# The queries of a long convolution: x1 stored a second time in blocks, and turned by VectorE instead of TensorE and ScalarE

**Trace summary.** One profiled execution on the slowest core, in us unless ns is written; L12 is line 12 of the kernel. 1 busy time (PEld: TensorE's weight loads), 2 busy tenths in 40 slices (PEclk: granted clock), 3 DMA queues, 4 the chain that ended last, 5 costly groups with the idle time before them and its releaser, 6 DMA issues.

```text
span 549.4 us, 11955 instructions
## 1 busy us (share of the span) xinstructions
PE 519.1 (94%) x3798; PEld 395.0 (72%) x3798; DVE 387.6 (71%) x1153; ACT 414.9 (76%) x978; POOL 388.8 (71%) x449
## 2 busy tenths in 40 slices
PE   6799999999999899999999999999999999998991
PEld 5678888788776577677767776777677767755660
DVE  2877789998769567876787777777776877763223
ACT  3456774357998788788878987898689868868981
POOL 2686885974996399859976996799679849861231
PEclk9999999999999899999999999999999999999997
DMA  8700454223100630113012210311031101001001
GB/s 215 202 0 29 150 162 129 76 58 117 39 2 9 217 122 2 59 59 114 2 58 95 77 46 12 115 57 57 0 117 36 38 19 59 2 2 39 1 20 38
DMA packets 26594, 36.44 MB, mean 66 GB/s; under 512 B 4474, under 2 KB 13818, under 8 KB 26554
## 3 DMA queue, kind: packets, MB, share of 16 engines
q1 hardware_dynamic: 26554, 35.94, 21.4%
HBM read 27.46 MB, written 8.47 MB: 65 GB/s over the span
## 4 chain that ended last, share of the span: by engine, by line
PE 83%; DVE 5%; POOL 4%; ACT 3%; issue 3%; DMA 1%; POOLq 0%; SPq 0%; DVEq 0%
PE p_cv L142 7%; PE p_cv L144 7%; PE p_cv L143 7%; PE p_n L1282 6%; PE p_n L1283 6%; PE p_n L1284 6%; PE p_qk L1269 5%; PE p_qk L1271 5%; PE p_x L1269 5%; PE p_x L1271 5%; PE p_ct L100 4%; PE p_s L1271 4%; PE p_s L1269 4%; PE p_qk L891 3%; PE p_n L902 2%
## 5 line engine op out<-in xcount | busy, mean ns | idle before, releaser
L1123 ACT ACTIVATE p_qk<-p_qk,rescale 128x256 f32<-128x256 f32 x192 | 78.4, 451 | 26.1 <-PE p_qk L1271 25.7
L142 PE MATMUL p_cv<-kv_hi,toe 128*128 128x288 f16 x320 | 91.6, 286 | 0.1
L144 PE MATMUL p_cv<-kv_hi,toe 128*128 128x288 f16 x320 | 91.6, 286 | 0.0
L143 PE MATMUL p_cv<-kv_lo,toe 128*128 128x288 f16 x320 | 91.6, 286 | 0.0
L1091 POOL TENSOR_TENSOR h_lo<-w,h_hi 128x256 f16<-128x256 f32 x88 | 59.3, 681 | 38.9 <-ACT h_hi L1140 38.3
L301 POOL TENSOR_TENSOR shared<-shared 128x1024 f32<-128x1024 f32 x32 | 75.5, 2359 | 14.9 <-DVE shared L261 14.8
L1123 ACT ACTIVATE p_x<-p_x,rescale 128x256 f32<-128x256 f32 x192 | 78.8, 457 | 5.4 <-PE p_x L1271 4.7
L1269 PE MATMUL p_qk<-x_hi,wg_hi 128*128 128x256 f16 x256 | 63.3, 274 | 7.0 <-DVE x_lo L289 3.6
L227 DVE TENSOR_TENSOR kv_lo<-kv,kv_hi 128x1152 f16<-128x1152 f32 x32 | 60.4, 1887 | 11.4 <-ACT kv_hi L191 10.7
L1282 PE MATMUL p_n<-wd_hi,h_hi 128*128 128x512 f16 x176 | 67.3, 383 | 0.7 <-POOL h_lo L1091 0.7
L1283 PE MATMUL p_n<-wd_lo,h_hi 128*128 128x512 f16 x176 | 67.2, 382 | 0.0
(11 more groups left out here) (172 smaller groups left out, 1299.2 us busy)
## 6 DMA issues: line engine op xcount, KB each, us to landing
toe<-toeplitz_rows SPq DMA_DIRECT2D x16, 512.0 KB, 3.8
cnat<-in_ctx SPq DMA_DIRECT2D x16, 256.0 KB
xq<-x_rows SPq DMA_DIRECT2D x16, 256.0 KB
xr<-x_rows SPq DMA_DIRECT2D x16, 256.0 KB
out_x<-fin SPq DMA_DIRECT2D x16, 256.0 KB
ring<-in_x SPq DMA_DIRECT2D x6, 512.0 KB, 3.7
x_rows<-ring SPq DMA_DIRECT2D x6, 512.0 KB, 3.4
shared<-in_L_ffn_gate_up_packed SPq DMA_DIRECT2D x1, 704.0 KB, 7.0
```

What stands on the lines that cost most here:

```text
L142: nc.tensor.matmul(dst, hi, kh, start=(mb == 0), stop=False)
L143: nc.tensor.matmul(dst, hi, kl, start=False, stop=False)
L144: done = nc.tensor.matmul(dst, lo, kh, start=False, stop=(mb == lb))
L1123: done = nc.scalar.activation(sums, sums, ACT.Copy, scale=rescale[:, p - 1, part * GI + i:part * GI + i + 1])
```

**Timings so far.**

| what | value |
|---|---|
| time, median of 3 runs | 551.12 us (550.42 to 551.61) |
| the profiled execution's own time | 551.09 us |
| its span in the profile | 549.4 us |
| TensorE busy | 519.1 us, 94% |
| VectorE busy | 387.6 us, 71% |
| ScalarE busy | 414.9 us, 76% |
| GpSimd busy | 388.8 us, 71% |
| DMA packets | 26,594, of them 4,474 under 512 B; 36.44 MB |

**Reference program.**

```python
def attn(x):                      # linear attention with a memory, per batch
    ...
    return jnp.einsum('bsd,hd->bsh', output, w_o)

def xattn(k, v, q, ssm_kernel, D, head_dim=8):       # k = v = ctx, q = x1
    B, HD, L = k.shape                               # 8, 256, 512
    k_, v_, q_ = (a.reshape(B, H, head_dim, L) for a in (k, v, q))
    kv = jnp.einsum('bhil,bhjl->bijhl', k_, v_)
    y = irfft(rfft(kv, n=2 * L) * rfft(ssm_kernel, n=2 * L))[..., :L]
    out = y + kv * D[None, None, None, :, None]
    return jnp.einsum('bijhl,bhil->bjhl', out, q_)   # back to (B, HD, L)

def ffn(x):                       # weights packed in 4 bits, with scales
    h = silu(gate) * up
    ...
    return y / rms

x = layernorm(x + attn(x))        # x1, (8, 256, 512) float32
x = layernorm(x + xattn(ctx, ctx, x))
x = layernorm(x + ffn(x))
```

**Modification.** A slot of x1 is now stored twice: in rows as before, and by eight further transfers into `x1_blocks`, in pieces of 32 floats (128 bytes), 512 pieces in each transfer. There the four 32-blocks of positions that belong together lie so that one VectorE instruction, a transpose in 32x32 blocks, brings a loaded half (`xq`) straight into the layout of `qv`. The four TensorE turns (`flip_q`) and the ScalarE copy (`keep_q`) of each half are gone; VectorE has `turn_q` in their place, as step `kq`. The load of `xq` waits for the stores in blocks, and the slots of the ring are free only when these have landed too. The step lists of all engines but the last VectorE, ScalarE and GpSimd ones are new. The last two stores have changed places.

```diff
-    def flip_q(g, p):
-        pe.wait_ge(cv.in_xq[p], (g + 1) * 16)
-        bank_free(f"qt{p}", g)
-        for k in range(LB):
-            done = flip(cv.p_ct[:, k * P:(k + 1) * P], cv.xq[p][:, k * P:(k + 1) * P])
-        done.then_inc(cv.q_flipped, 1)
...
-    def keep_q(g, p):
-        act.wait_ge(cv.q_flipped, g * 2 + p + 1)
-        wait(act, cv.termed, (g - 1) * 16 + 8 * p + 8)
-        nc.scalar.copy(cv.qv[p][:].rearrange("p (e r j) -> p e r j", e=2, j=8),
-                       cv.p_ct[:].rearrange("p (r e j) -> p e r j", e=2, j=8)).then_inc(cv.q_kept, 1)
...
+    def turn_q(g, p):
+
+        dve.wait_ge(cv.in_xq[p], (g + 1) * 16)
+        wait(dve, cv.termed, (g - 1) * 16 + 8 * p + 8)
+        nc.vector.transpose(cv.qv[p][:].rearrange("p (e r j) -> p r e j", e=2, j=8),
+                            cv.xq[p][:].rearrange("p (b k c) -> p k b c", k=KD, c=32)).then_inc(cv.q_kept, 1)
...
         def load_x(i):
             wait(sp, x1_stored[i % RING], 16 * (i // RING))
+            wait(sp, x1_blocked[i % RING], 128 * (i // RING))
...
             sp.dma_start(tokens(x1_rows, i), ring[i % RING][:]).then_inc(x1_stored[i % RING], 16)
+            for e in range(2):
+                rows = ring[i % RING][:, e, :].rearrange("p (k f c) -> p k f c", f=4, c=32)
+                for f in range(4):
+                    block = x1_blocks[8 * (i // 4):8 * (i // 4) + 8, i % 4, 32 * f + 16 * e:32 * f + 16 * e + 16, :]
+                    sp.dma_start(block.rearrange("g s (k c) -> g s k c", c=32), rows[:, :, f, :]).then_inc(
+                        x1_blocked[i % RING], 16)
...
+        def load_blocks(g, p):
+            sp.dma_start(cv.xq[p][:].rearrange("p (b c) -> p b c", b=4),
+                         x1_blocks[2 * g + p].rearrange("b p c -> p b c")).then_inc(cv.in_xq[p], 16)
...
                 for k in range(4):
-                    sp.wait_ge(x1_stored[k], 16)
+                    if name == "xq":
+                        sp.wait_ge(x1_blocked[k], 128)
+                    else:
+                        sp.wait_ge(x1_stored[k], 16)
...
-                    sp.wait_ge(cv.q_flipped, it * 2 + p + 1)
-                    load_rows(cv.xq, cv.in_xq, it + 1, p)
+                    sp.wait_ge(cv.q_kept, it * 2 + p + 1)
+                    load_blocks(it + 1, p)
...
         store(NG - 2, 1)
+        store(NG - 1, 1)
         store(NG - 1, 0)
-        store(NG - 1, 1)
...
-    START_PE = ("... w30 Oa4 Ob4 w31 w32 Xa6 V5 q0 c0 c1 q1 Xb6 c2 c3 M5 c4 f2 c5 S5 f3 c6 N5 Xa7 ...
+    START_PE = ("... w29 Ob4 Xa6 w30 w31 V5 w32 S5 M5 f3 Xb6 c0 c1 N5 c2 c3 Q6 c4 T5 c5 Oa5 c6 c7 ...
```

More of the change, by code:

```diff
@@ L84, in __init__ @@
         self.ctx_reversed, self.ctx_flipped, self.kT_kept = sem("ctx_reversed"), sem("ctx_flipped"), sem("kT_kept")
-        self.q_flipped, self.q_kept = sem("q_flipped"), sem("q_kept")
+        self.q_kept = sem("q_kept")
         self.kv_made, self.kv_high, self.kv_low = sem("kv_made"), sem("kv_high"), sem("kv_low")
@@ L95, in conv_on_tensor @@
 def conv_on_tensor(nc, pe, cv, ident):
-    drained = {"ct": cv.kT_kept, "qt": cv.q_kept, "rt": cv.x2_summed, "xt": cv.x2_low}
+    drained = {"ct": cv.kT_kept, "rt": cv.x2_summed, "xt": cv.x2_low}
     def flip(dst, src):
@@ L160, in flip_x2 @@
         done.then_inc(cv.x2_flipped, 1)
-    return bank_after, flip_ctx, flip_q, convolve, flip_r, flip_x2
+    return bank_after, flip_ctx, convolve, flip_r, flip_x2
 def conv_on_scalar(nc, act, cv):
@@ L196, in high_x2 @@
                        cv.p_ct[:].rearrange("p (k c) -> p k c", k=KD)).then_inc(cv.x2_high, 1)
-    return keep_kT, reverse_ctx, keep_q, high_kv, high_x2
+    return keep_kT, reverse_ctx, high_kv, high_x2
 def pair_products(cv, engine, ops, g, h):
@@ L290, in low_x2 @@
                                 cv.x2_hi[:, :, c], ALU.subtract).then_inc(cv.x2_low, 1)
-    return low_kv, make_terms, sum_x2, statistics_x2, norm_x2, low_x2
+    return low_kv, turn_q, make_terms, sum_x2, statistics_x2, norm_x2, low_x2
 def conv_on_pool(nc, pool, cv, halfneg):
@@ L317, in first_stage @@
 def first_stage(nc, sb, sem, keep, cv, bank, x, ctx_in, wq, wk, wv, wo, gate, M, z, ssm, ssm_d, gu_packed, gu_scales,
-                dn_packed, dn_scales, toeplitz_rows, x1_rows):
+                dn_packed, dn_scales, toeplitz_rows, x1_rows, x1_blocks):
     ident, halfneg = keep["ident"], keep["halfneg"]
@@ L373, in first_stage @@
     in_x = [sem(f"in_x{k}") for k in range(RING)]
+    x1_blocked = [sem(f"x1_blocked{k}") for k in range(RING)]
     x1_stored = [sem(f"x1_stored{k}") for k in range(RING)]
@@ L467, in step @@
                 for k in range(4):
-                    sp.wait_ge(x1_stored[k], 16)
+                    if name == "xq":
+                        sp.wait_ge(x1_blocked[k], 128)
+                    else:
+                        sp.wait_ge(x1_stored[k], 16)
                 if name == "xq":
                     if g > 0:
-                        sp.wait_ge(cv.q_flipped, i - 1)
-                    load_rows(cv.xq, cv.in_xq, g, p)
+                        sp.wait_ge(cv.q_kept, i - 1)
+                    load_blocks(g, p)
                 else:
@@ L481, in on_sync @@
             sp.wait_ge(x1_stored[i % RING], 16 * (i // RING + 1))
+            sp.wait_ge(x1_blocked[i % RING], 128 * (i // RING + 1))
     def on_pool(pool):
@@ L543, in on_scalar @@
     def on_scalar(act):
-        keep_kT, reverse_ctx, keep_q, high_kv, high_x2 = conv_on_scalar(nc, act, cv)
+        keep_kT, reverse_ctx, high_kv, high_x2 = conv_on_scalar(nc, act, cv)
         def keep_weight(m):
@@ L639, in step @@
                 keep_kT(i // 2, i % 2)
-            elif name == "kq":
-                keep_q(i // 2, i % 2)
             elif name == "hk":
@@ L649, in on_vector @@
     def on_vector(dve):
-        low_kv, make_terms, sum_x2, statistics_x2, norm_x2, low_x2 = conv_on_vector(nc, dve, cv)
+        low_kv, turn_q, make_terms, sum_x2, statistics_x2, norm_x2, low_x2 = conv_on_vector(nc, dve, cv)
         def constants():
@@ L837, in step @@
                 low_kv(i // 4, i % 4)
+            elif name == "kq":
+                turn_q(i // 2, i % 2)
             elif name == "tm":
@@ L852, in on_tensor @@
     def on_tensor(pe, flips):
-        _, flip_ctx, flip_q, convolve, flip_r, flip_x2 = flips
+        _, flip_ctx, convolve, flip_r, flip_x2 = flips
         def flip(dst, src):
@@ L987, in step @@
                 flip_ctx(i // 2, i % 2)
-            elif name == "q":
-                flip_q(i // 2, i % 2)
             elif name == "c":
@@ L999, in on_tensor, with periods @@
         return step
-    free = [(sq_made, SLOTS), (xT_kept, 2 * SLOTS), (oT_kept, SLOTS), (z_made, 2 * SLOTS), (x1_stored[3], 16),
-            (x1_stored[4], 16)]
+    free = [(sq_made, SLOTS), (xT_kept, 2 * SLOTS), (oT_kept, SLOTS), (z_made, 2 * SLOTS), (x1_blocked[3], 128),
+            (x1_blocked[4], 128)]
     return (on_sync, on_tensor, on_vector, on_scalar, on_pool), free
-def periods(nc, sb, sem, keep, cv, bank, free, ctx_in, toeplitz_rows, x1_rows, out):
+def periods(nc, sb, sem, keep, cv, bank, free, ctx_in, toeplitz_rows, x1_rows, x1_blocks, out):
     ident, halfneg = keep["ident"], keep["halfneg"]
@@ L1044, in load_toe, with load_blocks @@
             sp.dma_start(cv.toe[p][:], rows[bass.ds(g * 2 + p, 1)]).then_inc(cv.in_toe[p], 16)
+        def load_blocks(g, p):
+            sp.dma_start(cv.xq[p][:].rearrange("p (b c) -> p b c", b=4),
+                         x1_blocks[bass.ds(2 * g + p, 1)].rearrange("a b p c -> p (a b) c")).then_inc(cv.in_xq[p], 16)
         def load_rows(dst, signal, g, p):
@@ L1172, in body @@
                     high_kv(g + 1, 0)
-                elif s[:2] == "kq":
-                    keep_q(g + 1, int(s[2]))
                 elif s[:2] == "xt":
@@ L1228, in body @@
                     make_terms(g, int(s[2:]))
+                elif s[:2] == "kq":
+                    turn_q(g + 1, int(s[2]))
                 elif s[:2] == "lk":
@@ L1253, in on_tensor @@
     def on_tensor(pe, flips):
-        bank_after, flip_ctx, flip_q, convolve, flip_r, flip_x2 = flips
+        bank_after, flip_ctx, convolve, flip_r, flip_x2 = flips
         def gate_up(f, i, p):
@@ L1299, in body @@
                     flip_ctx(g + 1, int(s[2]))
-                elif s[:2] == "qt":
-                    flip_q(g + 1, int(s[2]))
                 elif s[0] == "c":
@@ L1324, in decoder_layer @@
     x1_rows = nc.dram_tensor("x1_rows", [B, S, D], F32, kind="Internal").ap()
-    START_SYNC = ("cx2 x3 x4 st0 x5 cx3 tw0 toe1 st1 toe0 x6 st2 st3 xq0 xq1 xr1 x7 xr0 xq3 toe2 cx4 xq2 xq5 st4 xr3 "
-                  "cx5 xr2 toe3 xq4 toe4 st5 cx6 st6 toe5 st7 cx7").split()
-    START_PE = ("iw0 Xa0 iw1 Xb0 iw2 iw3 iz0 Q0 V0 S0 M0 Xa1 N0 Xb1 f0 w0 w1 w2 Q1 Xa2 T0 w3 f1 Oa0 w4 Ob0 w5 w6 V1 "
[8 rows of a table removed]
-                "+g8_3 +g10_2 +g9_3 +y0_6 +qt1 +g10_3 +d1 +y0_7 +xt0 +y0_8 +y0_9 +y0_10 +xt1").split()
```

(47 more changed lines are left out.)

**Outcome.** Change in run time: -2.2%.

The changed kernel takes 538.99 us (median of 4 runs, 538.29 to 539.25) against 550.77 us for the kernel before, run beside it: a ratio of 0.978, with a 95% interval of 0.9765 to 0.9799. That is some 12 us less, where 5.4 us were forecast.

What follows compares the result with a forecast made beforehand. The prediction took TensorE to bound the kernel where the change acts: 551.1 us, less 6.9 for the turns removed, plus 1.5 for TensorE's waits in the first stage, gave 545.7 us, range 539 to 556.

Steps and rivals of the forecast that it cites:

- The turns leave 16 x 0.43 = 6.9 us: TensorE's list: 16 groups of four turns go, 0.43 us each; 4.3 us in the periods, 2.6 in the first stage.
- What leaves its list shortens the span nearly one for one: TensorE, busy 44.53 of 45 us in a period: work removed there shortens the span almost equally, by 6.9 us.
- The swapped last stores and the new lists I put at zero: Kernel's end and engines' step lists: the new store order and new lists were forecast to change the time by nothing.
- 1.5 us lost to storing in blocks: First stage: the added block transfers delay the first queries, so TensorE waits through VectorE, a net loss of 1.5 us.
- The estimate of 34 ns for a small piece: First stage DMA: about 34 ns a packet, so a slot's 4,096 pieces of 128 B fill 16 engines for 9 us.
- at 92 to 96: First stage: the first queries may be ready only near 92 to 96 us, against being turned at 85.75 before.
- VectorE has room: VectorE, 33.69 of 45 us busy, can take two of the 16 added transposes in a period, 0.6 to 1.2 us each.
- the jam of queues by the block stores: Queues: queries and ring reloads over 10 us late, TensorE idle 12 us, 556 us; chance of any slower result 0.24.

**Why the prediction fell short.**

The main cause of the gain: TensorE bounds the kernel, 64 turns with 7.0 us of its time are gone, and with the new lists the 7.0 us came off in full. The lists and the swapped last stores brought some 5 us more, where the forecast had nothing for them. With the turns put back into the new lists the kernel took 547.6 us at the better of two placings, 8.6 more than the changed one (549.8 at the other). The same turns taken out of the old lists gave only 1.3 us (549.8 against 551.1).

- "The turns leave 16 x 0.43 = 6.9 us": right as a sum of work. From the starts of the matmuls it went from 508.1 to 501.1 us. By the Trainium skill, page "TensorE: Matmul & The Clock Gate", Part 4, a TensorE transpose of 128x128 bf16 took about 275 ns in one kernel. The trace has 273 ns for one of 128x128 float32, but the next matmul starts 0.109 us later, and that distance is the price in a full stream.
- "What leaves its list shortens the span nearly one for one": this step failed as a rule. It held in the changed kernel because of its new lists. In the old ones TensorE came early to a PSUM bank that ScalarE was still rescaling: the next matmul started 0.39 us after its forerunner in place of 0.11, just where 0.43 us of turns had stood. Waits rose from 24.5 to 30.3 us. A busy share of 44.53 of 45 us in a period said nothing of that, as the turns were filling a gap.
- "The swapped last stores and the new lists I put at zero": the largest miss. The stores alone are worth 1.1 us (540.1 with them in the old order). Beginning with what lands first gave 0.7 us at the first matmul (5.3 to 4.6 us). Shorter waits gave 3.2 us, from 24.5 to 21.3, with an even period going from 52.36 to 51.20 us for 0.87 us of turns. Half of these 3.2 us are clock and not waiting, in the profiled executions: in the old lists TensorE stood for 2.1 us at the end of the first stage, and 1.1 us later its granted clock fell from 1.00 to 0.50 for 3.4 us, which cost 1.6 us; in the new lists the wait there is 0.27 us, and the clock stays at 1.00, with the turns or without them. With the 7.0 us of the turns these terms sum to 11.9. New lists and swapped stores with the turns still there gave 3.4 us (547.6).
- "1.5 us lost to storing in blocks": not there. Without that storing the changed kernel took 538.9 us against 539.0. The estimate of 34 ns for a small piece was too high. It was taken from 2 us in which the trace has 539 packets of 4 B to 2 KB, so it was an average over sizes. With the blocks the queue's packets took 29.5% of 16 engines' 537.4 us, without them 22.2% of 537.0 us, 629 us more for 39,552 more packets (32,768 of them pieces of 128 B), so 16 ns each on the average, and 4 us of 16 engines for a slot in place of 9. The queries were turned at 87.3 us, not at 92 to 96, and the new list wanted the first only at 86.5. By the Trainium skill, page "DMA: Bandwidth & Descriptors", Specifications, transfers under 512 B don't reach line rate. The trace agrees: 128 B in 16 ns are 8 GB/s an engine, against about 27 GiB/s that the page gives for one. It cost nothing here: the engines were idle for a third of the stretch from 50 to 100 us, and the first queries landed near 87.0 us, before VectorE came to them.
- "VectorE has room": right for the changed kernel. One turn took 0.69 us (forecast 0.6 to 1.2), and VectorE's busy time is 383 us, from 388. In the old lists the turns of the first queries stood ahead of VectorE's first products, and TensorE waited 1.1 us for these.

The measured 538.99 us lies just below the range of 539 to 556, which had room mostly on the slow side; so the jam of queues by the block stores was weighed too much and the lists not at all.

How the 12.1 us (551.1 to 539.0) divide between turn and lists has no single answer: alone, the turn gave 1.3 and the lists with the stores 3.4; together 12.1. Both single kernels carry steps that I placed by hand, and moving the two turn steps of a period by one and three places, with their copies by one, was worth 2.1 us. So part of the missing 7.4 us is my placing; how much stays open.

**What to carry to other kernels.**

- On an engine with a fixed order, taking work out is worth what it costs only if what stands next is ready. Look at the instruction behind it: what is it waiting for, and since when is that free? If it is another engine's output, reorder along with the removal.
- A diff that brings new orders can't be put at zero. Sum the waits of the bounding engine from the starts of its instructions (24.5 us here, behind a 94% busy share): that is the most that an order can win. Look at the granted clock too: 1.6 of the 24.5 us were matmuls at half the clock behind a wait of 2.1 us, so a long wait can cost more than its own length.
- A slower path for data (10 us later here) is free if the first user stands later still; compare the landing with the use, not the transfer with the transfer.

**What the runs showed of the hardware.**

- A store in pieces of 128 B, 512 pieces to a transfer, held SyncE's queue about 0.6 to 0.8 us an issue (median 0.76 for the slots in the ring; the longest of all 4.0), against 0.38 for a store in rows of 2 KB. The blocks of the last slot ahead of the queries took 7.73 us for their eight issues, and 2.9 us more to be landed. At 16 ns a packet they fill 16 engines for only 4 us; whether the issuing or the other transfers of the time (DMA share 0.79) set the pace is not separated.
- VectorE's transpose of 128x512 float32 in 32x32 blocks, its input and output both strided, took 694 ns (661 to 702 in the changed kernel).
- TensorE's granted clock fell from 1.00 to 0.50 from 183.4 to 186.8 us, after TensorE had stood for 2.1 us and worked again for 1.1 us. Matmuls of 128x512 then started 0.43 us apart, not 0.216. Behind a wait of 0.27 us at the same step it stayed at 1.00.
- Of two stores of 256 KB at the very end, the second issued 0.65 us later than it might be moved the end by 1.1 us.
